# Rows of places as bytes instead of 16-bit numbers in a four-layer graph network

## What was changed

The rows of places are unsigned bytes instead of bf16 numbers, in memory and in the four buffers that they are read into. `lay_places` evicts the turned places as bytes. The numbers, the loops, the waits, the count of transfers and the compare instructions stay.

```diff
-    m.dloc_rows = dram("dloc_rows", [NG * K, P], BF16)
-    m.sloc_rows = dram("sloc_rows", [NG * K, P], BF16)
+    m.dloc_rows = dram("dloc_rows", [NG * K, P], U8)
+    m.sloc_rows = dram("sloc_rows", [NG * K, P], U8)
...
-        laid = [a.bitcast(BF16).rearrange("p (b e) -> p b e", e=P) for a in parts_of(m.table, blocks * P // 2, blocks * P // 2)]
+        laid = [a.bitcast(U8).rearrange("p (b e) -> p b e", e=P) for a in parts_of(m.table, blocks * P // 4, blocks * P // 4)]
...
-        ef_t, w1_ef, places, oh_t, out = parts_of(m.acc, DEEP * P, K * F, DEEP * GP // 2, SLOTS * GP, SLOTS * GP)
+        ef_t, w1_ef, places, oh_t, out = parts_of(m.acc, DEEP * P, K * F, DEEP * GP // 4, SLOTS * GP, SLOTS * GP)
...
-        places = places.bitcast(BF16).rearrange("p (s e) -> p s e", s=DEEP)
+        places = places.bitcast(U8).rearrange("p (s e) -> p s e", s=DEEP)
...
-        places = sb("e_places", [P, SLOTS, G * P], BF16)
+        places = sb("e_places", [P, SLOTS, G * P], U8)
...
-        places = sb(f"f_places_{layer}", [P, DEEP, G * P], BF16)
+        places = sb(f"f_places_{layer}", [P, DEEP, G * P], U8)
```

More of the change, by code:

```diff
@@ L17 @@
 BF16 = mybir.dt.bfloat16
+U8 = mybir.dt.uint8
 F16 = mybir.dt.float16
```

## What the kernel has to compute

```python
# layer 1
msg_input = concatenate([h[rows], h[cols], edge_features], axis=-1)
hidden = gelu(msg_input @ W1 + b1)
out = segment_sum(hidden @ W2 + b2, rows, num_segments=n)
# layer 2
x_j = x[src_idx]
agg = segment_sum(x_j, dst_idx, num_segments=n)
# layer 3
vals = coeff * x[src][:, ki] * sh[:, kj]
out = zeros.at[dst].add(zeros.at[:, ko].add(vals))
```

## Baseline

| what | value |
|---|---|
| time, median of 3 runs | 10627.42 us (10626.85 to 10633.23) |
| the profiled execution's own time, its span | 10650.84 us, 10649.1 us |
| TensorE matmul, busy share of the span | 88% |
| VectorE, ScalarE, GpSimd, busy share | 73%, 43%, 45% |
| DMA, mean over the span | 195 GB/s |
| reads of places in the two expansions | 284 of 512 KB |
| reads of places in `layer1_terms` | 142 of 512 KB |
| reads of places in `layer1_sums` | 568 of 128 KB |

### Its profile

How to read it: one execution, slowest core, us unless ns; L and a number is a source line. 1 busy time by engine, 2 the same in 40 slices (tenths; PEclk the granted TensorE clock), 3 DMA queues, 4 the chain that set the end, 5 groups by cost and what they waited for, 6 DMA issues and landing times. The chain is left out here.

```text
span 10649.1 us, 299623 instructions
## 1 busy us (share of the span) xinstructions
PE 9343.3 (88%) x71454; PEld 8303.9 (78%) x71455; DVE 7809.2 (73%) x21606; ACT 4566.5 (43%) x12216; POOL 4777.3 (45%) x5663
## 2 busy tenths in 40 slices
PE   5677777775999999999899999999788887889998
PEld 3566666664899999989767769999677776788997
DVE  8866666665888888889966668999666555656885
ACT  0133333332888888820400006666333554323454
POOL 0277777776577777720045550000000775002774
PEclk9988888887999999999999999999799999999998
DMA  8155555554355555579467778776599777576446
GB/s 352 59 195 195 195 194 194 195 194 170 117 156 156 156 156 155 156 223 280 123 229 261 259 252 224 220 220 189 178 321 318 211 206 164 167 233 197 123 122 97
DMA packets 1458630, 2080.28 MB, mean 195 GB/s; under 512 B 174891, under 2 KB 986515, under 8 KB 1453459
## 3 DMA queue, kind: packets, MB, share of 16 engines
q1 hardware_dynamic: 1241746, 1494.95, 44.1%
q0 software_dynamic: 216832, 584.75, 18.7%
HBM read 1039.66 MB, written 1039.36 MB: 195 GB/s over the span
## 5 line engine op out<-in xcount | busy, mean ns | idle before, releaser
L728 POOL DMA_INDIRECT edges_by_dst<-segment_sums,o_index x1664 | 1667.7, 1002 | 913.4 <-issue 487.1
L1841 POOL DMA_INDIRECT node_table<-h_by_src,d_index x568 | 548.4, 966 | 2074.1 <-DVE d_index L1852 1893.7
L680 PE MATMUL o_look_ps<-node_table,o_onehot_t 98*128 98x196 f32 x3328 | 948.1, 415 | 449.7 <-DVE segment_sums L588 418.3
L1895 ACT ACTIVATE d_onehot<-d_onehot_bf 128x512 f32<-128x512 bf16 x1136 | 765.6, 674 | 810.7 <-DVE d_onehot_bf L1858 596.6
L680 PEld LDWEIGHTS o_look_ps<-node_table,o_onehot_t 98*128 98x128 f32 x3328 | 581.1, 218 | 622.0 <-DVE segment_sums L588 431.2
L1841 POOL DMA_INDIRECT node_table<-g_by_src,d_index x568 | 546.3, 962 | 940.2 <-DVE d_index L1852 732.8
L1282 POOL COPY a_stack<-a_rows_in 128x128 f32<-128x128 f32 x1704 | 860.3, 536 | 7.6 <-DMA a_rows_in<-edges_by_dst 4.8
L1511 PEld LDWEIGHTS c_sum_ps<-node_table,segment_sums 128*128 128x128 f32 x4544 | 598.1, 192 | 272.6 <-issue 272.6
L1729 DVE COPY f_out<-f_own_ps 128x256 f32<-128x256 f32 (+1 forms) x1136 | 402.8, 355 | 553.8 <-DMA h_by_src<-f_out 226.8
L1760 ACT ACTIVATE f_out<-f_own_ps 128x256 f32<-128x256 f32 (+1 forms) x1136 | 375.9, 331 | 972.2 <-DMA h_by_src<-f_out 409.5
L701 ACT ACTIVATE o_onehot_t<-o_onehot_t_ps 98x512 f32<-98x512 bf16 x416 | 248.4, 597 | 1239.9 <-PE o_onehot_t_ps L639 1225.2
(11 more groups left out here) (213 smaller groups left out, 25105.6 us busy)
## 6 DMA issues: line engine op xcount, KB each, us to landing
b_rows_in<-messages_by_src SPq DMA_DIRECT2D x568, 258.0 KB
messages_by_src<-node_table SPq DMA_DIRECT2D x416, 352.0 KB
e_hidden<-hidden_by_src SPq DMA_DIRECT2D x568, 256.0 KB
f_places<-sloc_rows SPq DMA_DIRECT2D x284, 512.0 KB, 5.1
h_by_src<-f_out SPq DMA_DIRECT2D x568, 256.0 KB
hidden_by_src<-node_table SPq DMA_DIRECT2D x416, 349.5 KB
a_rows_in<-edges_by_dst SPq DMA_DIRECT2D x568, 146.0 KB
edges_by_dst<-node_table SPq DMA_DIRECT2D x40, 2048.0 KB, 50.2
```

What stands on the lines that cost most here:

```text
L680: pe.matmul(look_ps[k % 2][:, at:at + 2 * W], oh_t[:, k % SLOTS, j * P:(j + 1) * P], m.before_unit[:, k % 2, j, :, :].rearrange("d c s -> ...
L728: pool.indirect_dma_start(m.by_a, bass.IndirectOffsetOnAxis(ap=index[:, k, j:j + 1], axis=0), rows[:, k, j, :], None).then_inc(sent.sems[k ...
L1841: pool.indirect_dma_start(other[:, k, :, :].rearrange("p g c -> p (g c)"), None, source, bass.IndirectOffsetOnAxis(ap=index[:, k, :], axis ...
L1895: act.activation(oh[:, k % 2, :, :], oh_bf[:, k % 2, :, :].rearrange("p n g -> p g n"), ACT.Copy).then_inc(widened.sem, 1)
```

## On the chip

New time over old: 0.9859, so faster.

The kernel with bytes takes 10,480.08 us (median of 4, 10,478.59 to 10,484.57) beside 10,630.02 us of the kernel before (10,626.85 to 10,633.23): ratio 0.9859, 95% interval 0.9847 to 0.9871, 150 us less.

A forecast was written before the change was run, and what follows sets the result against it. The prediction took TensorE to bound layer 1, and the expansions once halved places shortened the DMA work and store waits. Sum: 10,627 - 75 - 50 - 5 = 10,497 us, range 10,425 to 10,575.

The forecast's parts named there:

- 75 us in the expansion of layer 2: First expansion: its time falls from 700 to 625 us, with part of the start-up and store latency left standing.
- 50 in that of layer 3: Second expansion: its time falls from 638 to 588 us, with part of the start-up and store latency left standing.
- 5 in layer 1: Layer 1 loops: TensorE sets the pace, so fewer bytes free nothing; 5 us for the few waits for places.
- a sixth and a quarter of the DMA work: Expansions of layers 2 and 3: halved places cut DMA work from 637 to 531 us and 453 to 340 us.
- TensorE becomes the bound at 604 and 571 us: Expansions of layers 2 and 3: stores land sooner, waits shrink, and matmuls of 604 and 571 us set the pace.
- bytes would cost VectorE nothing in the compare: VectorE's compare of bytes with the place: keeps its 479 ns, below the 684 ns of a two-source f32 operation.
- The way to a slower kernel that the prediction named: Compare at 684 ns, 0.2 us more per group, while stores' waits are latency: 10,660 us; chance of slower 0.08.

## Afterwards

### Why the prediction was right, and where its terms were off

**The cause.** The change is faster by 1.4% because the reads of places in the two expansions move half the bytes, and VectorE and ScalarE, which evict the products into the output buffers, wait less for the stores that share the DMA engines with these reads: 538 us instead of 636 in the expansion of layer 2, 315 instead of 539 in that of layer 3 (both engines together). With reads of the old size put back in those two loops alone, and everything else left as bytes, the kernel took 10,601.43 us beside 10,601.65 us of the kernel before on that chip: nothing of the gain was left. With the reads of the kernel with bytes cut once more to a quarter (one group's row read for four groups, one run), the two loops lost another 45 and 15 us. The reads themselves are hardly waited for: VectorE stood for them twice in the two loops, 47.5 us before and 46.5 after. The order within the queue is not the main cause: with the 16-bit reads issued by ScalarE, on a queue apart from the stores, the kernel took 10,666.04 us, slower than before, and the wait for the stores in layer 3 was 556 us. In layer 2 it was 603 us, so a smaller share of the order there is not excluded.

**The loops that gain.** The prediction put the gain into the expansions and next to none into layer 1. The trace gives 61 and 77 us for the expansions, 7 us for the loop that builds the terms of layer 1, and 0 for its sums, where TensorE is busy 1015 of 1020 us at a DMA share of 0.76 before and 0.62 after.

**The mis-sized terms.** The forecast was 75 us in the expansion of layer 2, 50 in that of layer 3, and 5 in layer 1; it was 61, 77 and 7. The two misses on the expansions, 14 us too much and 27 too little, partly cancel, so that the total came near (130 us forecast, 150 measured) is in part luck. The prediction took a sixth and a quarter of the DMA work (busy share times stretch) to go, 106 and 113 us; it was 95 and 94 us, the same in both loops, as both shed the same bytes, 64 KB in each of 568 groups. Of these, 64% came off the time in layer 2 and 82% in layer 3. The loop with the lower DMA share (0.71 against 0.91) gave back more: a mean share of 0.71 did not mean that bytes were cheap there.

**The step that failed: TensorE becomes the bound at 604 and 571 us.** The prediction took the busy time of the matmuls as the least time of each expansion. In layer 2 TensorE did not become the bound: after the change the evictions still stand 538 us for the stores, at a DMA share of 0.85, and with the reads cut once more to a quarter the loop lost another 45 us. In layer 3 it came near, busy 541 of 561 us. Nor were those sums floors. The expansion of layer 3 ended at 561.6 us, below its 571, and with a quarter of the reads that of layer 2 took 600.3, below its 604. Matmul time in the records of layer 2 shrank with the loop (604 to 593 to 573 us for the same 4,544 matmuls), because the records overlap more where matmuls follow one another without a break. Each shows 275 ns at the median in every trace, but eight between two breaks show 1.15 us (144 ns each, layer 2 of the kernel before) and 64 in an unbroken row 7.42 us (116 ns each, layer 3 with a quarter of the reads):

```profile
7816.12 1.15 PE L1745 MATMUL f_own_ps<-segment_sums,f_onehot_t 128*128 x8 [1.08 <-DVE f_onehot_t L1721]
9202.23 7.42 PE L1746 MATMUL f_own_ps<-node_table,f_onehot_t 128*128 x64 [0.17 <-issue]
```

At 116 ns each, 4,544 take 527 us, an estimate of the least time, well under both sums. Taken as a floor, the sum of 571 would have allowed 67 us in layer 3; 77 came.

**The compare.** That bytes would cost VectorE nothing in the compare was expected and held: 476 ns against 479 ns for 128x512. The way to a slower kernel that the prediction named, a compare of bytes at the 684 ns of a two-source f32 operation while the waits for the stores are latency, did not occur. The Trainium skill, page "VectorE: DVE Perf Modes", section "Mode 2×_2P — use both read ports for one tensor", says that a one-source operation in SBUF gives two results a cycle through its two ports without packing, in f32 too. The rows agree in that the compare stays below 684 ns and takes 476 ns with an 8-bit source and 479 with a 16-bit one; by which mode it ran no run shows.

**What stays open.** The wait for the stores contains the engines' time on the bytes and a latency that no run took apart. Why layer 3 gave back the larger part of its DMA work is argued only: its stores find the engines less taken between the reads. The run with the reads on the other queue was 64 us slower than before, and the cause of that stays open too.

### What to carry to other kernels

Data that is broadcast into all partitions is paid in the bytes that all partitions receive, not in the bytes held in memory: 512 small numbers cost 128 KB a group as 16-bit and 64 KB as 8-bit, and where stores wait on the same DMA engines that is time, even at a mean DMA share of 0.71. Halving them is worth nothing where another engine is busy for the whole loop, so read the wait that ends last in each loop first. Before splitting transfers, count what the issuing engine needs for one issue, waits included.

### What the runs showed of the hardware that was not expected

An issue of a transfer that shows 0.34 us in the records takes SyncE about 0.7 us with what stands around it. With a read of 128 KB and a store for each group, the two came every 1.42 us and SyncE stood still for 6 us in 806, beside 174 us in 706 with one read for four groups: eight issues for four groups bound a loop that five did not. Five are not far from it either. In layer 3 of the kernel with bytes, SyncE's issues show 3.56 us from one read over four stores to the next, where four groups take 3.95 us on average:

```profile
9306.74 0.35 SPq L1772 DMA_DIRECT2D f_places<-sloc_rows  x1
9307.52 2.47 SPq L1780 DMA_DIRECT2D g_by_src<-f_out  x4
9310.30 0.35 SPq L1772 DMA_DIRECT2D f_places<-sloc_rows  x1
```

Eviction of 128x1024 from PSUM on VectorE, 16-bit in, is slower with an 8-bit destination. It happens twice in the launch and costs 1 us. VectorE's and ScalarE's evictions of the turned places after:

```profile
L1403 DVE CAST node_table<-l_places 128x1024 uint8<-128x1024 bf16 x2 | 2.4, 1220 | 1.0 <-PE l_places L1393 1.0
...
L1414 ACT ACTIVATE node_table<-l_places 128x1024 uint8<-128x1024 bf16 x2 | 1.9, 1020 | 563.1 <-PE l_places L1393 563.1
```

Before, with a 16-bit destination, the two took 686 and 1021 ns: the byte costs VectorE 534 ns more, and ScalarE nothing.
